# Expert outputs in three rounded products, one tile behind, in a routed layer of a four-layer network; a sigmoid mask in two halves

### What does this kernel compute?

```python
# layer 2, token mixer: 16 heads of rank 64, sigmoid scores, both directions
message_F = einsum('bcsr,bctr->bcst', qz_u, qz_v)
qh = sigmoid(message_F / REG_H)
qh_v1 = einsum('bcst,bctr->bcsr', qh, qz_v)
qh_v2 = einsum('bcst,bcsr->bctr', qh, qz_u)
...
# layer 3, experts: each token goes to the expert of its largest probability
route = sigmoid(x @ Wr + br)
max_prob, max_ind = max(route, axis=1), argmax(route, axis=1)
for e in range(8):
    mask = (max_ind == e)[:, None]
    y = gelu(x @ W1[e]) @ W2[e]         # 256 -> 1024 -> 256
    out = out + mask * y
out = out * max_prob
```

### What was edited?

In the expert stage:

- `hidden`, `outputs`: TensorE now does the hidden products of tile n, turns the rows of tile n + 1, and then does the output products of tile n - 1. After the last tile the outputs of that tile alone are left.
- The output product is no longer one float32 product but three in the rounded type F32R, of the high and low parts of h and W2: high x high, high x low, low x high.
- ScalarE copies W2 (128x2048) and each gelu half (128x512) to rounded high parts; VectorE subtracts them to give the low parts. The low part of W2 overwrites W2 in its ring place. The high part of W2 has two places, and its copy for tile n waits until the output of tile n - 2 is ready.
- Rows and outputs of a tile have eight places in place of four. Rows of tile n + 2 are asked for just ahead of the weights of tile n, in place of the rows of tile n behind its weights.

In the mixer of layer 2 `inside_sequences` masks each half of the sigmoids by itself and signals each; TensorE waits for a half at a time; and in the first group of a chunk the mask stands ahead of the copy `rows_v(1)` on VectorE.

```diff
-        "expert": [("xT", 0)] + [x for n in range(NTILE) for x in (("h", n, 0), ("h", n, 1), ("xT", n + 1), ("y", n)) ...
+        "expert": [("xT", 0)] + [x for n in range(NTILE + 1) for x in (("h", n, 0), ("h", n, 1), ("xT", n + 1), ("y", n - 1)) ...
...
@@ SyncE
             for n in range(RING, NTILE):
-                if n == E3:
+                if n == E3 - 2:
                     sp.wait_ge(table_ready, 1)
+                if E3 <= n + 2 < NTILE:
+                    load_rows(n + 2)
                 load_weights(n)
-                load_rows(n)
...
@@ TensorE, mixer of layer 2
-                        pe.wait_ge(q_masked, G * u + g + 1)
                         for half in range(2):
+                            pe.wait_ge(q_masked, 2 * (G * u + g) + half + 1)
...
@@ TensorE, experts
-                pb = slots.take(pe, ("y", n), ("h", n, 0), ("h", n, 1))
-                for fb in range(FB3):
-                    last = pe.matmul(pb[:, 0, 0:D], e_h[:, n % 2, fb, :], ring_w2[u][:, fb, :],
-                                     start=(fb == 0), stop=(fb == FB3 - 1))
+            def outputs(n):
+                pe.wait_ge(w2e_low, n + 1)
+                pe.wait_ge(h_low, 2 * n + 2)
+                pb = slots.take(pe, ("y", n))
+                u = n % RING
+                w_parts = (w2_high_at[n % 2], ring_w2_low[u])
+                for k, (a, b) in enumerate(PARTS):
+                    for fb in range(FB3):
+                        last = pe.matmul(pb[:, 0, 0:D], e_h_parts[a][:, n % 2, fb, :].bitcast(F32R),
+                                         w_parts[b][:, fb, :].bitcast(F32R),
+                                         start=(k == 0 and fb == 0), stop=(k == 2 and fb == FB3 - 1))
...
+                for n in range(NTILE + 1):
+                    if n < NTILE:
+                        hidden(n)
+                    if n + 1 < NTILE:
+                        tile_T(n + 1)
+                    if n > 0:
+                        outputs(n - 1)
...
@@ ScalarE
+            def second_weights_high(n):
+                u = n % RING
+                sc.wait_ge(w_in[u], 32 * (n // RING + 1))
+                if n >= 2:
+                    sc.wait_ge(y_ready, n - 1)
+                sc.copy(w2_high_at[n % 2].bitcast(F32R), ring_w2[u]).then_inc(w2e_is_high, 1)
...
+                        sc.copy(e_h_parts[0][:, n % 2, at].bitcast(F32R), e_h[:, n % 2, at]).then_inc(h_high, 1)
+                    if n + 1 < NTILE:
+                        second_weights_high(n + 1)
...
@@ VectorE, mixer of layer 2
                     def inside_sequences(g):
...
+                        for half in range(2):
+                            slots.emptied(v, ("F", u, g, half))
+                            at = a2_q[:, g % 2, half * 8:half * 8 + 8, :]
+                            v.tensor_tensor(at, at, small[:, 3, :].unsqueeze(1).to_broadcast([T, C2 // 2, T]),
+                                            ALU.mult).then_inc(q_masked, 1)
                     for g in range(G):
+                        if g == 0:
+                            inside_sequences(0)
                         if g + 1 < G:
                             rows_v(g + 1)
-                        if g == 0:
-                            inside_sequences(0)
...
@@ VectorE, experts
+            def second_weights_low(n):
+                u = n % RING
+                v.wait_ge(w2e_is_high, n + 1)
+                v.tensor_tensor(ring_w2_low[u].bitcast(F32R), ring_w2[u], w2_high_at[n % 2],
+                                ALU.subtract).then_inc(w2e_low, 1)
...
+                for n in range(NTILE + 1):
+                    if n < NTILE:
+                        hidden_low(n, 0)
                     if n + 1 < NTILE:
                         tile_T(n + 1)
+                    if n < NTILE:
+                        hidden_low(n, 1)
+                    if n > 0:
+                        tile_out(n - 1)
                     if n + 2 < NTILE:
                         tile_rows(n + 2)
+                    if n + 1 < NTILE:
+                        second_weights_low(n + 1)
```

More of the change, by code:

```diff
@@ L62 @@
 RING = 4
+ROWS = 8
 REGION = (NTOK + TILE - 1) // TILE
@@ L206, in unit_lists @@
         "attn3": list(attn(2, routed=True)),
-        "expert": [("xT", 0)] + [x for n in range(NTILE) for x in (("h", n, 0), ("h", n, 1), ("xT", n + 1), ("y", n))
-                                 if x != ("xT", NTILE)],
+        "expert": [("xT", 0)] + [x for n in range(NTILE + 1) for x in (("h", n, 0), ("h", n, 1), ("xT", n + 1), ("y", n - 1))
+                                 if x[1] in range(NTILE)],
     }
@@ L395, in tower @@
         r_block = sb("r_block", [1, LATER], I32)
-        e_token = sb("e_token", [P, RING], U32)
+        e_token = sb("e_token", [P, ROWS], U32)
         def view(t, at, *dims, parts=None):
@@ L447, in tower @@
         ring_w2 = [view(t, at + 2048, FB3, D) for t, at in ring]
+        ring_w2_low = [view(t, at + 2048, FB3, D) for t, at in ((w0_rounded, 0), (wf1_parts, 0), (w2a_parts, 0),
+                                                               (w2a_parts, 4096))]
         blocks = E3 * REGION + LATER + 1
@@ L516, in tower @@
         w_in = [sem(f"w_in{k}") for k in range(RING)]
-        rows_in = [sem(f"rows_in{k}") for k in range(RING)]
+        rows_in = [sem(f"rows_in{k}") for k in range(ROWS)]
         tile_normed = sem("tile_normed")
         y_ready = sem("y_ready")
-        y_sent = [sem(f"y_sent{k}") for k in range(RING)]
+        w2e_is_high, w2e_low = sem("w2e_is_high"), sem("w2e_low")
+        h_high, h_low = sem("h_high"), sem("h_low")
+        y_sent = [sem(f"y_sent{k}") for k in range(ROWS)]
         f0_x = view(act, 0, 2, 2, KB, CH)
@@ L583, in tower @@
         r_xT = view(w1, o + 760, KB, CH)
-        xe, e_xn, xeT = view(act, 0, RING, ROW), view(act, 1040, 2, D), view(act, 1552, 2, KB, P)
-        e_h, ye = view(act, 2064, 2, FB3, P), view(act, 4112, RING, D)
+        xe, ye = view(act, 0, ROWS, ROW), view(act, ROWS * ROW, ROWS, D)
+        o = ROWS * (ROW + D)
+        e_xn, xeT, e_h = view(act, o, 2, D), view(act, o + 512, 2, KB, P), view(act, o + 1024, 2, FB3, P)
+        o += 3072
+        e_h_parts = [view(act_parts, o + 2048 * n, 2, FB3, P) for n in range(2)]
+        w2_high_at = [uT_high[:, :].rearrange("p (f d) -> p f d", d=D), view(act_parts, o + 4096, FB3, D)]
         def groups(i, first, n=G):
@@ L685, in load_rows @@
             def load_rows(n):
-                if n >= RING:
-                    sp.wait_ge(y_sent[n % RING], 16 * (n // RING))
+                if n >= ROWS:
+                    sp.wait_ge(y_sent[n % ROWS], 16 * (n // ROWS))
                 by_block = sorted_x.rearrange("(n p) d -> n p d", p=TILE)
@@ L692, in load_rows @@
                     src = by_block[bass.ds(at, 1), :, :].rearrange("n p d -> (n p) d")
-                sp.dma_start(xe[:, n % RING, :], src).then_inc(rows_in[n % RING], 16)
+                sp.dma_start(xe[:, n % ROWS, :], src).then_inc(rows_in[n % ROWS], 16)
             sp.wait_ge(rstd_ready.sem, rstd_ready.before("attn3"))
@@ L704, in _ @@
                 sp.wait_ge(rows_sent[n], 8 * NGROUP)
-            for n in range(RING):
+            for n in range(E3):
                 load_rows(n)
             for n in range(RING, NTILE):
-                if n == E3:
+                if n == E3 - 2:
                     sp.wait_ge(table_ready, 1)
+                if E3 <= n + 2 < NTILE:
+                    load_rows(n + 2)
                 load_weights(n)
-                load_rows(n)
-            for k in range(RING):
-                sp.wait_ge(y_sent[k], 16 * len(range(k, NTILE, RING)))
+            for k in range(ROWS):
+                sp.wait_ge(y_sent[k], 16 * len(range(k, NTILE, ROWS)))
         @block.gpsimd
@@ L844, in _ @@
                 pool.indirect_dma_start(
[L845 to L849, removed]
+                    out=out, out_offset=bass.IndirectOffsetOnAxis(ap=e_token[:, n % ROWS:n % ROWS + 1], axis=0),
+                    in_=ye[:, n % ROWS, :], in_offset=None, bounds_check=NTOK - 1, oob_is_err=False
+                ).then_inc(y_sent[n % ROWS], 16)
+            for k in range(ROWS):
+                pool.wait_ge(y_sent[k], 16 * len(range(k, NTILE, ROWS)))
         @block.tensor
@@ L1420, in tile_T, with hidden @@
                 done(last, ("xT", n))
-            def tile(n):
+            def hidden(n):
                 u = n % RING
@@ L1433, in tile @@
                     done(last, ("h", n, half))
-                if n + 1 < NTILE:
-                    tile_T(n + 1)
-                pb = slots.take(pe, ("y", n), ("h", n, 0), ("h", n, 1))
-                for fb in range(FB3):
-                    last = pe.matmul(pb[:, 0, 0:D], e_h[:, n % 2, fb, :], ring_w2[u][:, fb, :],
-                                     start=(fb == 0), stop=(fb == FB3 - 1))
+            def outputs(n):
[9 more added lines that the diff above has]
```

(47 more changed lines are left out.)

### What did one profiled run look like?

One profiled execution on the slowest core, in us unless ns is written; L12 is line 12 of the kernel. 1 busy time (PEld: TensorE's weight loads), 2 busy tenths in 40 slices (PEclk: granted clock), 3 DMA queues, 4 the chain that ended last, 5 costly groups with the idle time before them and its releaser, 6 DMA issues.

```text
span 1222.2 us, 21996 instructions
## 1 busy us (share of the span) xinstructions
PE 1086.9 (89%) x9258; PEld 871.4 (71%) x9258; DVE 746.1 (61%) x1497; ACT 416.2 (34%) x693; POOL 198.3 (16%) x171
## 2 busy tenths in 40 slices
PE   6899999898999999999999998699789987499997
PEld 4788866676655588687887876587567665388886
DVE  6778767777766737256473589988688676211110
ACT  3656633663222224031221321121166553111111
POOL 1101112201511100000000024443321022211111
PEclk8899999989999999999999999999899888599999
DMA  8750032000000000000000001000030000477780
GB/s 296 248 186 3 2 121 94 1 1 1 1 1 1 1 1 2 1 2 1 1 3 1 2 1 44 1 1 1 1 139 2 2 14 25 170 262 278 295 305 9
DMA packets 29076, 76.79 MB, mean 63 GB/s; under 512 B 5411, under 2 KB 22116, under 8 KB 23346
## 3 DMA queue, kind: packets, MB, share of 16 engines
q1 hardware_dynamic: 26274, 72.32, 16.2%
q0 software_dynamic: 2704, 3.06, 0.8%
HBM read 57.93 MB, written 18.40 MB: 62 GB/s over the span
## 4 chain that ended last, share of the span: by engine, by line
PE 62%; DVE 25%; ACT 4%; issue 4%; POOL 1%; DMA 1%; DVEq 0%; SPq 0%; POOLq 0%
PE ps L886 11%; PE ps L1363 7%; PE ps L876 6%; PE ps L1438 6%; PE ps L1431 6%; PE ps L1348 4%; PE ps L1204 3%; PE ps L1318 2%; DVE work L2022 2%; DVE work L2021 2%; PE ps L992 2%; PE ps L1335 2%; DVE stats L1854 2%; PE ps L946 2%; DVE xhat L1835 2%
## 5 line engine op out<-in xcount | busy, mean ns | idle before, releaser
L737 POOL TENSOR_TENSOR var_eps<-moments,c_eps 92x4 f32<-92x4 f32 x31 | 7.9, 256 | 626.1 <-DVE mean L1861 626.0
L1363 PE MATMUL ps<-work,w2a 128*128 128x368 f32 x256 | 80.3, 473 | 3.6 <-issue 3.6
L1363 PEld LDWEIGHTS ps<-work,w2a 128*128 128x128 f32 x256 | 48.3, 190 | 33.6 <-issue 4.2
L1809 ACT ACTIVATE work<-ps 128x512 f32<-128x512 f32 x38 | 22.7, 597 | 143.7 <-PE ps L1431 143.7
L1403 PE MATMUL ps<-wf,work 128*92 128x256 f32 x192 | 49.3, 401 | 10.9 <-DVE h L2424 10.1
L992 PE MATMUL ps<-ident,work 92*92 92x92 f32 x512 | 51.9, 257 | 7.6 <-ACT work L1541 5.6
L1541 ACT ACTIVATE work<-work 92x736 f32<-92x736 f32 x64 | 52.3, 819 | 17.6 <-DVE work L2022 17.4
L1570 ACT COPY work<-ps 92x736 f32<-92x736 f32 x64 | 46.8, 770 | 30.7 <-PE ps L992 30.5
L992 PEld LDWEIGHTS ps<-ident,work 92*92 92x92 f32 x512 | 45.1, 132 | 16.5 <-issue 7.7
L1870 DVE TENSOR_TENSOR h<-h,ps 92x1024 f32<-92x1024 f32 x20 | 24.3, 1216 | 52.6 <-PE ps L1375 24.3
L1204 PE MATMUL ps<-xT,wf 128*128 128x368 f32 x144 | 52.2, 506 | 0.0
(11 more groups left out here) (330 smaller groups left out, 2669.9 us busy)
## 6 DMA issues: line engine op xcount, KB each, us to landing
w2a<-in_W SPq DMA_DIRECT2D x18, 1024.0 KB, 7.1
sorted_x<-zrow SPq DMA_DIRECT2D x108, 130.0 KB, 2.5
w<-in_W SPq DMA_DIRECT2D x10, 1024.0 KB
wf<-in_W SPq DMA_DIRECT2D x10, 1024.0 KB, 7.1
w2a<-in_w2a SPq DMA_DIRECT2D x1, 4096.0 KB, 12.2
w2a<-in_w SPq DMA_DIRECT2D x2, 1280.0 KB, 5.2
work<-sorted_x SPq DMA_DIRECT2D x19, 130.0 KB, 2.1
wf<-in_wf SPq DMA_DIRECT2D x1, 2316.5 KB
```

The costliest lines, as they stand in the source:

```text
L1363: last = pe.matmul(pb[:, m, 0:CH], wt[:, j, m * P:(m + 1) * P], a2_uv[:, b, j, :], start=(b == 0 and j == 0), stop=(b == 1 and j == 7))
```

### How fast was the old version?

| | before |
| --- | --- |
| time, median of 3 runs (lowest to highest) | 1227.49 us (1227.41 to 1229.59) |
| the profiled execution: its own time, its span | 1223.96 us, 1222.2 us |
| TensorE matmul (PE), busy | 1086.9 us, 89% |
| VectorE (DVE), busy | 746.1 us, 61% |
| ScalarE (ACT), busy | 416.2 us, 34% |
| GpSimd (POOL), busy | 198.3 us, 16% |
| chain that ended last, share on PE, on DVE, on ACT | 62%, 25%, 4% |
| gelu of half a tile (L1809), mean of 38 | 597 ns |
| output products (L1438) and hidden products (L1431) in that chain | 6% and 6% |

### What did the forecast say?

TensorE was taken to set the pace in the expert stage, with transfers nearest behind. From 1227.5 us, 22 (expert stage) and 5.5 (mixer waits) came off, giving 1200; 1 us for transfers made 1201 us, range 1194 to 1212.

### What happened to the run time?

Run time went down by 2.9%.

| | before | after |
| --- | --- | --- |
| time, median (lowest to highest) | 1227.45 us (1223.95 to 1229.59) | 1192.60 us (1189.47 to 1193.57) |
| ratio after to before, 95% interval | | 0.9714 (0.9685 to 0.9743) |
| span of the profiled execution | 1222.2 us | 1191.2 us |
| busy: TensorE, VectorE, ScalarE | 1086.9, 746.1, 416.2 us | 1071.0, 814.1, 472.9 us |
| mixer of layer 2, its four chunks, between the statistics of h around them | 300.8 us | 293.3 us |

The medians differ by 35 us, the two traces by 31 us: the trace before came from one of the quicker executions of that kernel. In the traces the expert stage gives 24.7 us and the mixer 7.4 us (300.78 - 293.33); the other stages give the small rest, with either sign.

What follows compares the result with a forecast made beforehand.

Steps and rivals of the forecast that it cites:

- the step of a tile: Expert stage: 7.99 us falls to 3.8 + 0.25 + 2.8 = 6.85 us, 1.15 us less, times 19, about 22 us.
- an allowance for transfers: Expert stage: 1 us added for steps in which transfers bind, their 6.3 us of work being 92% of the new step.
- the length of the mixer's waits: Layer 2 mixer: with the mask first, the 1.44 us wait in each of four chunks goes, saving 5.5 us.
- the price of an idle gap at its length alone: Layer 2 mixer: 1.44 us a chunk, 5.5 us in all, with no term for the clock behind the wait.
- Both halves of the saving: Expert stage, a tile: 0.5 us idle before the outputs goes, and output products fall from about 3.4 to 2.8 us.
- Room on the other engines: Expert stage: VectorE's about 5 us and ScalarE's about 4.8 us a tile must fit into the 6.85 us step.
- The strongest way to the other side: Expert stage: W2 chain or 2.1 MB weights stretch the step to 8.4 us, kernel about 1230 us; chance of slower 0.04.

### Why the prediction had the direction right and fell short in size

The forecast was 1201 us with a range from 1194 to 1212 us; the kernel takes 1192.6 us. It is faster for the reasons given, but by 35 us where 26.5 were forecast, and lies just outside the range. The errors were small and nearly all on one side: of the 8.4 us between forecast and time, the step of a tile has 2.7, an allowance for transfers that was not needed 1, the length of the mixer's waits 0.5, and the clock behind these waits, which had no term, about 3 (supported, but not measured closely); some 1 us is left open. Two steps failed in the main: the price of a tile's step, and the price of an idle gap at its length alone.

- **Main cause.** The expert stage gives 24.7 us of the gain: a tile takes 6.63 us in place of 7.99, and the stage 137.4 us in place of 162.1. With the expert part alone the kernel was 24.8 us faster (ratio 0.9798, 0.9762 to 0.9833). Two things make it up. With the output products one tile behind but still in float32 the stage took 148.5 us, so 13.7 us come from TensorE no longer waiting for the gelu; the three rounded products, put on top of that, give the other 11.1 us.
- **The step of a tile was priced too long: the first term that failed.** The prediction had 3.8 (hidden products) + 0.25 (transposes) + 2.8 (outputs) = 6.85 us, a saving of 1.15 us. Start to start these are 3.57 + 0.14 + 2.92 = 6.63 us. The 3.8 is near the printed duration of the hidden group, 3.73 us, which runs on past the start of the next. The outputs, at 0.122 us each, are close to the 0.117 scaled from 0.168 us at 368 columns, and slightly dearer. The saving is 1.36 us, and 18 such steps are 24.5 us, against the 22 us that the forecast took from 19.
- **Both halves of the saving were priced too small.** The forecast put the wait for the gelu at 0.5 us, the idle time that the profile prints, and the products at 3.4 us before against 2.8 after. One tile behind with float32 products a tile went from 7.99 to 7.25 us, 0.74 less: the outputs start 0.22 us after the transposes and no longer 0.90. The rounded products then took it to 6.63 us, another 0.62 less. The float32 products of before last 3.52 us (1099.56 to 1103.08), not 3.4.
- **Room on the other engines: held.** Forecast were about 5 us a tile on VectorE and 4.8 on ScalarE; they have 4.8 and 4.0 us of the 6.63. TensorE is busy for 50.00 of 50 us.
- **Transfers: not the limit.** The forecast allowed 1 us for steps in which they bind. The DMA share rose from 0.79 to 0.94, near the 92% that the forecast worked out, and from the outputs of the first tile on TensorE has no idle time in the stage.
- **The mixer's wait: mechanism right, size short.** In each of its four chunks TensorE waited 1.44 us for the mask of the first group. The forecast put the four at 5.5 us, where they add up to 5.8. The waits are worth 6.0 us: the four chunks, each taken from a trace in which its clock did not fall, went from 77.98, 72.45, 72.49 and 76.43 us to 76.41, 70.93, 70.94 and 75.05. With the mixer's change alone the kernel was 9.2 us faster (6 to 12).
- **What the forecast left out, the second term that failed: an idle gap of TensorE can cost clock as well.** The forecast put a wait at its length and the clock behind it at nothing. The mixer works in four chunks. In the five traced kernels that keep the mixer's waits empty, six of the ten second and third chunks took 73.9 to 75.6 us, not 72.5, with a stretch in which the granted clock is at its lower level (0.50) behind the wait of 1.44 us; the mean of the ten excesses over 72.46 us is 1.5 us, for two such chunks about 3 us an execution. In the first and fourth chunks no such stretch was seen, and the two kernels without the waits have no second or third chunk over 71.2 us. Other gaps of 0.9 to 1.2 us stand in the mixer of these two kernels as well, and no fall follows them. With products that nobody reads put into the waits of the kernel before, the time went down by 1.8 us (ratio 0.9985, 0.9969 to 1.0002), which fits but does not settle the size, nor by itself that there is any. So the account of the timed 35 us is 24.7 + 6.0 + about 3, which leaves 1 us within its interval; the 3 us are the mean of ten chunks, not a measured difference of times.
- **The strongest way to the other side** was a chain that stretches the step to 8.4 us: output ready, W2 copy, its subtraction, copy of the turned rows. In the traced step it ends at 1094.36 us, 0.69 us ahead of the hidden products that need it at 1095.05, so it came close and did not bind. Another chain, gelu, copy and subtraction of the low part, binds where it has no place of its own. With the same three products in the tile's own step TensorE idled 1.89 us a tile, the step became 10.27 us and the kernel took 1266.66 us, 3.5% more than before. Most of that is the clock: behind the gap the output products took 4.4 us in place of 2.9, and with the gap filled by products that nobody reads the stage was 26.5 us shorter.

The Trainium skill, in "FP8 and Floating Point Precision", section "TensorE Precision Notes", says that a true float32 product makes four passes through the array. The traces agree roughly: 8 float32 products of 256 columns take 3.46 us, 0.43 us each (start to start, one tile behind), against 0.122 us for each rounded one, 3.5 times as long. So three rounded products are cheaper than one float32 product, by 0.54 us for the eight blocks of a tile.

### What carries over to other kernels?

Take the length of a stretch on TensorE from start to start, not from the duration of a group. Where a product needs prepared operands (an activation, a split into high and low parts), give it the place behind the next tile's first products. Here that place alone saved 13.7 us and let the cheaper product save 11.1 us more; without it the kernel with the cheaper product was 42 us slower than before. Count an idle gap of TensorE as its length plus the clock that may follow; if a gap can't be closed, a test with idle products in it shows what the clock costs.

### What did the runs show of the hardware?

- In the kernel with the rounded products in the tile's own step, a gap of 1.89 us a tile was followed by output products at a mean clock of 0.61, and the hidden products behind them ran at full clock again. With the gap filled down to 0.15 us the clock was 1.00 for 140 us and the stage 26.5 us shorter, with more work on TensorE. The Trainium skill, in "TensorE: Matmul & The Clock Gate", section "HAM oscillation — how this bites in real kernels", describes such a fall at every turn of a loop in which TensorE waits 3 to 5 us for a transfer. These traces agree on the fall at every turn, with the lower level at 0.50 (1.2 GHz), but here a gap of 1.89 us was enough for it.
- The gaps of 0.5 us ahead of the outputs in the kernel before, one a tile, left the clock at 1.00. Gaps of 1.44 us, one a chunk, brought the lower clock in some chunks and not in others of the same program: that may be the source of a part of the 8 us over which executions of the kernel before scatter (1221.6 to 1229.6 us), which is not shown, as one execution of it was traced.
- Transfers at a share of 0.94 and 353 GB/s, over 50 us, delayed no product.
